# Third edge stage of a graph network kernel: pairs of tiles in plain f32, and the gathered gate part added by an identity product

## The edit

The third edge stage works on two tiles at a time, and the split into high and low parts goes away: the hidden layer, the gate, C and D\_ are products of plain f32 operands. The attributes of two tiles are turned together, one tile in each half of the partitions, and the weights `w1e` and `wge` hold zeros where the other tile's attributes lie. The gate's bank takes, beside the product with `wge`, an identity product of the gathered rows for each tile, in place of VectorE's addition, and ScalarE's sigmoid reads the bank. VectorE makes one-hot matrices four tiles at a time and the messages for a pair; GpSimd keeps only the gathers. The product that adds b2 stays in `float32r` and covers 512 columns and 128 rows.

```diff
-        weh, wel = sb("weh", [P, 2 * D], R32), sb("wel", [P, 2 * D], R32)
-        w2h, w2l = sb("w2h", [P, KC, D], R32), sb("w2l", [P, KC, D], R32)
+        w1e = sb("w1e", [P, 2, D])
+        wge = sb("wge", [P, 2, D])
+        w2s = sb("w2s", [P, KC, D])
         bpg = sb("bpg", [P, 2 * D])
         b2w = sb("b2w", [64, D])
-        b2h = sb("b2h", [64, D], R32)
-        ones_r = sb("ones_r", [64, P], R32)
+        b2h = sb("b2h", [P, 2, D], R32)
+        ones_r = sb("ones_r", [P, P], R32)
...
-        onehot = sb("onehot", [P, U, P], R32)
+        onehot = sb("onehot", [P, U, P])
...
-        attrT = sb("attrT", [P, 2, P], R32)
-        HTh, HTl = sb("HTh", [P, 2, KC, P], R32), sb("HTl", [P, 2, KC, P], R32)
-        gs, msg = xs, st[:, :, :].rearrange("p s n -> p (s n)").rearrange("p (s n) -> p s n", s=MS)
-        mh, ml = sb("mh", [P, MS, D], R32), sb("ml", [P, MS, D], R32)
+        sg = early[:, 2 * D:4 * D].rearrange("p (s n) -> p s n", s=2)
+        sg2 = early[:, 0:4 * D].rearrange("p (s n) -> p s n", s=2)
+        attrT = sb("attrT", [P, 2, 2, P])
+        HT = sb("HT", [P, 2, 2 * D])
+        msg = st
...
-                            pool.wait_ge(e["gs"], c * BODY + j + 1)
+                            pool.wait_ge(e["gp"], c * PAIRS + j // 2 + 1)
...
-                        if L == 2 and not (first and j < LOW_LAG):
-                            message_low(c, j - LOW_LAG)
...
+            def hot_quad(c, i):
+                par, h = i * CH // U, i * CH % U
+                dve.wait_ge(rec_in[i], c * PER[2] + (BEFORE[2] + PER[2]))
+                if h == 0:
+                    dve.wait_ge(rec_in[i + 1], c * PER[2] + (BEFORE[2] + PER[2]))
+                    dst_of = rec[:, par * U * RW:(par + 1) * U * RW].bitcast(F32).rearrange("p (t w) -> p t w", w=RW)[:, :, 2]
+                    V.tensor_tensor(local[:, par, :], dst_of, node0[:, bass.ds(c * BODY + par * U, U)], ALU.subtract)\
+                        .then_inc(located, 1)
+                    dve.wait_ge(located, c * 2 + (par + 1 + TURNS * 2))
+                V.tensor_tensor(onehot[:, h:h + CH, :], lane[:, :].unsqueeze(1).broadcast_to([P, CH, P]),
+                                local[:, par, h:h + CH].unsqueeze(2).broadcast_to([P, CH, P]), ALU.is_equal)\
+                    .then_inc(hot[2], 1)
+            def message(c, p):
+                o = p % 2
+                dve.wait_ge(e["sig"], c * PAIRS + (p + 3))
+                dve.wait_ge(e["core"], c * PAIRS + (p + 3))
+                dve.wait_ge(summed[2], c * PAIRS + (p + 1))
+                V.tensor_tensor(msg[:, o, :], ps[4 + o][:, :], sg2[:, o, :], ALU.mult).then_inc(e["msg"], 1)
+            def add_pair(c, p):
+                dve.wait_ge(summed[2], c * PAIRS + (p + 3))
+                for t in range(2):
+                    j = (2 * p + t) % BODY
+                    b = dve.snap(blk_regs[j], min_val=0, max_val=USED - 1)
+                    dve.wait_ge(done[2], c * BODY + (2 * p + t + BODY))
+                    a = acc_(b)
+                    V.tensor_tensor(a, a, ps[7][:, t * D:(t + 1) * D], ALU.add).then_inc(done[2], 1)
...
+                for p in range(PAIRS):
+                    if not first or p >= SUM_LAG:
+                        if p == SUM_LAG and not first:
+                            load_blocks(0, c)
+                        add_pair(c, p - SUM_LAG)
+                    if p % 2 == 0:
+                        hot_quad(c, p // 2)
+                    if not first or p >= 1:
+                        message(c, p - 1)
...
+            def attr_turned(c, i):
+                act.wait_ge(e["at"], c * RING + (i + 1))
+                act.wait_ge(e["gp"], c * PAIRS + (2 * i + 2))
+                A.activation(attrT[:, i % 2, :, :].rearrange("p t n -> p (t n)"), ps[6][:, 0:2 * P], ACT.Copy)\
+                    .then_inc(e["atc"], 1)
+            def hidden(c, p):
+                act.wait_ge(e["ht"], c * PAIRS + (p + 1))
+                act.wait_ge(e["core"], c * PAIRS + (p + 1))
+                A.activation(HT[:, p % 2, :], ps[p % 2][:, :], ACT.Relu).then_inc(e["relu"], 1)
+            def gate_of(c, p):
+                act.wait_ge(e["gp"], c * PAIRS + (p + 5))
+                act.wait_ge(e["msg"], c * PAIRS + (p + 1))
+                A.activation(sg2[:, p % 2, :], ps[2 + p % 2][:, :], ACT.Sigmoid).then_inc(e["sig"], 1)
+            def act_turn(c, last=False):
+                for p in range(PAIRS):
+                    if p % 2 == 0 and not (last and p == PAIRS - 2):
+                        attr_turned(c, p // 2 + 1)
+                    hidden(c, p)
+                    gate_of(c, p)
...
+            def A(c, i):
+                pe.wait_ge(attr_in[i % RING], (c + (i // RING + 1)) * (16 * CH))
+                pe.wait_ge(e["atc"], c * RING + (i + 1))
                 pe.sem_inc(went_on, 1)
+                for t in range(2):
+                    a = i % RING * CH + 2 * t
+                    last = T_.transpose(ps[6][:, t * P:(t + 1) * P], attr[:, a:a + 2, :].rearrange("p t n -> p (t n)"),
+                                        ident[:, :])
+                last.then_inc(e["at"], 1)
+            def B(c, p):
+                aT = attrT[:, p // 2 % 2, p % 2, :]
+                for t in range(2):
+                    rows_in(2, c, 2 * p + t)
+                pe.wait_ge(e["atc"], c * RING + (p // 2 + 2))
+                pe.wait_ge(e["relu"], c * PAIRS + (p + 1))
+                for t in range(2):
+                    for k in range(KC):
+                        o = ps[p % 2][:, (t * KC + k) * P:(t * KC + k + 1) * P]
+                        T_.matmul(o, G[:, (2 * p + t) % U, k * P:(k + 1) * P], ident[:, :], is_transpose=True,
+                                  start=True, stop=False)
+                        last = T_.matmul(o, w1e[:, t, k * P:(k + 1) * P], aT, start=False, stop=True)
                 last.then_inc(e["ht"], 1)
+                pe.wait_ge(e["sig"], c * PAIRS + (p + 1))
+                T_.matmul(ps[2 + p % 2][:, :], aT, wge[:, :, :].rearrange("p t n -> p (t n)"), start=True, stop=False)
+                for t in range(2):
+                    last = T_.matmul(ps[2 + p % 2][:, t * D:(t + 1) * D], ident[:, :], G[:, (2 * p + t) % U, D:2 * D],
+                                     start=False, stop=t == 1)
+                last.then_inc(e["gp"], 1)
+            def C(c, p):
+                pe.wait_ge(e["relu"], c * PAIRS + (p + 3))
+                pe.wait_ge(e["msg"], c * PAIRS + (p + 1))
+                o = p % 2
+                T_.matmul(ps[4 + o][:, :], ones_r[:, :], b2h[:, :, :].rearrange("p t n -> p (t n)"), start=True, stop=False)
+                for t in range(2):
+                    for k in range(KC):
+                        last = T_.matmul(ps[4 + o][:, t * D:(t + 1) * D], HT[:, o, (t * KC + k) * P:(t * KC + k + 1) * P],
+                                         w2s[:, k, :], start=False, stop=t == 1 and k == KC - 1)
+                last.then_inc(e["core"], 1)
+            def D_(c, p):
+                pe.wait_ge(hot[2], c * RING + (p // 2 + 1))
+                pe.wait_ge(e["msg"], c * PAIRS + (p + 3))
+                pe.wait_ge(done[2], c * BODY + (2 * p + BODY))
+                for t in range(2):
+                    last = T_.matmul(ps[7][:, t * D:(t + 1) * D], onehot[:, (2 * p + t) % U, :], msg[:, p % 2, t * D:(t + 1) * D],
+                                     start=True, stop=True)
+                last.then_inc(summed[2], 1)
...
+                for p in range(PAIRS):
+                    if p % 2 == 0 and not (last and p == PAIRS - 2):
+                        A(c, p // 2 + 1)
+                    B(c, p)
+                    if not first or p >= 1:
+                        C(c, p - 1)
+                    if not first or p >= 2:
+                        D_(c, p - 2)
+            pe.wait_ge(s_ld["parts"], 16 * 7)
```

More of the change, by code:

```diff
@@ L40 @@
 RING = BODY // CH
+PAIRS = BODY // 2
 TURNS = TILES // BODY
@@ L50 @@
 NI = 5
-MS = 4
-SUM_LAG = 4
-LOW_LAG = 5
+SUM_LAG = 3
 LATE = 12
@@ L179, in program @@
         weighted = early[:, 0:U * P].rearrange("p (s n) -> p s n", s=U)
-        onehot = sb("onehot", [P, U, P], R32)
+        onehot = sb("onehot", [P, U, P])
         attr = early[:, U * P:U * P + BODY * DE].rearrange("p (s n) -> p s n", s=BODY)
-        ts, sg = (early[:, k * 2 * D:(k + 1) * 2 * D].rearrange("p (s n) -> p s n", s=2) for k in range(2))
-        attrT = sb("attrT", [P, 2, P], R32)
-        HTh, HTl = sb("HTh", [P, 2, KC, P], R32), sb("HTl", [P, 2, KC, P], R32)
-        gs, msg = xs, st[:, :, :].rearrange("p s n -> p (s n)").rearrange("p (s n) -> p s n", s=MS)
-        mh, ml = sb("mh", [P, MS, D], R32), sb("ml", [P, MS, D], R32)
+        sg = early[:, 2 * D:4 * D].rearrange("p (s n) -> p s n", s=2)
[3 more added lines that the diff above has]
+        msg = st
         ps = [ctx.enter_context(nc.psum_tensor(f"ps{i}", [P, 512], F32)) for i in range(8)]
@@ L218, in program @@
         done = [sem(f"done{L}") for L in range(5)]
```

(125 more changed lines are left out.)

## The computation

```python
src, dst = (edge_index[0], edge_index[1])
ei = jnp.concatenate([x[src], edge_attr], axis=-1)      # 256 + 64 columns
core = jnp.maximum(ei @ W1 + b1, 0.0) @ W2 + b2
gate = jax.nn.sigmoid(ei @ Wg + bg)
msg = gate * core
agg = jax.ops.segment_sum(msg, dst, num_segments=x.shape[0])
out = agg + x
```

## The kernel as it stood

| | us |
|---|---|
| three executions | 8388.62, 8392.98, 8393.28 |
| median | 8392.98 |
| lowest of the three, beside the span of the profiled execution | 8388.62, 8388.8 |
| busy in that span: TensorE / VectorE / GpSimd / ScalarE | 5935.1 / 4873.8 / 5646.8 / 1589.4 |
| busy from 3740 to 5740 us (2000 us): TensorE / VectorE / GpSimd / ScalarE | 1988.87 / 1709.68 / 1389.25 / 1041.43 |

### Its profile

One profiled execution on the slowest core, in us unless ns is written; L12 is line 12 of the kernel. 1 busy time (PEld: TensorE's weight loads), 2 busy tenths in 40 slices (PEclk: granted clock), 3 DMA queues, 4 the chain that ended last, 5 costly groups with the idle time before them and its releaser, 6 DMA issues.

```text
span 8388.8 us, 140131 instructions
## 1 busy us (share of the span) xinstructions
PE 5935.1 (71%) x24740; PEld 3871.8 (46%) x24740; DVE 4873.8 (58%) x13638; ACT 1589.4 (19%) x4697; POOL 5646.8 (67%) x5880
## 2 busy tenths in 40 slices
PE   5999006666635776769999999995566664766662
PEld 2444003333323333338888888884333333333332
DVE  8500005555534555558888888888555556555548
ACT  3544000000010000025555555552000001000002
POOL 0577777777787777717777777775677772777771
PEclk9999557767676766679999999997677767677666
DMA  5454014444513333334444444442333332333341
GB/s 159 148 157 139 3 19 107 107 107 107 96 34 92 106 106 106 106 88 123 124 124 124 123 124 124 124 123 62 116 106 106 106 106 52 106 106 106 106 99 62
DMA packets 805723, 867.91 MB, mean 103 GB/s; under 512 B 580461, under 2 KB 625859, under 8 KB 792759
## 3 DMA queue, kind: packets, MB, share of 16 engines
q0 software_dynamic: 251904, 656.71, 29.6%
q1 hardware_dynamic: 532180, 99.36, 6.4%
q10 hardware_dynamic: 21600, 111.42, 3.4%
HBM read 713.40 MB, written 151.47 MB: 103 GB/s over the span
## 4 chain that ended last, share of the span: by engine, by line
PE 47%; issue 15%; POOL 13%; DMA 12%; DVE 7%; DVEq 5%; SPq 1%; POOLq 0%; ACT 0%; ACTq 0%
PE ps L1287 21%; POOL r_src L469 11%; PE ps L1361 7%; PE ps L1370 3%; PE ps L1362 3%; DMA arena<-t_h,rec 3%; DMA arena<-t_x,rec 3%; DVEq L755 3%; PE ps L1344 2%; DMA arena<-t_y,rec 2%; DMA arena<-t_rel,rec 2%; PE ps L1346 2%; DVE acc L782 2%; POOL arena L493 2%; PE ps L1350 2%
## 5 line engine op out<-in xcount | busy, mean ns | idle before, releaser
L1287 PE MATMUL ps<-arena,onehot 128*128 128x256 f32 (+1 forms) x4992 | 2195.8, 570 | 1295.7 <-DVE onehot L775 435.1
L782 DVE TENSOR_TENSOR acc<-acc,ps 128x256 f32 (+1 forms) x4160 | 1752.4, 421 | 1767.7 <-PE ps L1287 1634.9
L1287 PEld LDWEIGHTS ps<-arena,onehot 128*128 128x128 f32 x4992 | 1166.5, 268 | 2324.0 <-issue 1493.8
L469 POOL DMA_INDIRECT r_src<-scat x800 | 953.1, 1191 | 505.5 <-issue 501.8
L1287 PE MATMUL ps<-arena,early 128*128 128x256 f32 x1664 | 711.2, 558 | 768.2 <-DMA arena<-t_rel,rec 565.3
L493 POOL DMA_INDIRECT arena<-t_pg,rec x832 | 798.6, 960 | 269.4 <-DMA rec<-r_dst 108.6
L775 DVE TENSOR_SCALAR onehot<-lane,rec 128x128 fp32r<-128x128 f32 x2496 | 769.1, 324 | 355.3 <-issue 233.2
L493 POOL DMA_INDIRECT arena<-t_rel,rec x832 | 789.5, 949 | 268.1 <-issue 174.0
L493 POOL DMA_INDIRECT arena<-t_h,rec x832 | 787.9, 947 | 266.1 <-issue 159.9
L493 POOL DMA_INDIRECT arena<-t_y,rec x832 | 788.2, 947 | 258.2 <-issue 159.1
L493 POOL DMA_INDIRECT arena<-t_x,rec x832 | 788.0, 947 | 258.3 <-issue 162.3
(11 more groups left out here) (161 smaller groups left out, 10322.6 us busy)
## 6 DMA issues: line engine op xcount, KB each, us to landing
t_rel<-arena ACTq DMA_DIRECT2D x100, 1024.0 KB, 4.1
rec<-r_dst SPq DMA_DIRECT2D x1664, 3.0 KB
early<-in_edge_attr SPq DMA_DIRECT2D x832, 32.0 KB
arena<-t_rel,rec POOLq DMA_INDIRECT x832, 2.8
arena<-t_h,rec POOLq DMA_INDIRECT x832, 2.7
arena<-t_pg,rec POOLq DMA_INDIRECT x832, 3.4
arena<-t_x,rec POOLq DMA_INDIRECT x832, 2.7
arena<-t_y,rec POOLq DMA_INDIRECT x832, 2.7
```

The source lines that it names most:

```text
L469: pool.indirect_dma_start(out=(r_dst, r_src)[k], in_=r, in_offset=None, out_offset=bass.IndirectOffsetOnAxis(ap=r[:, rw - 1:rw], axis=0))\
L782: V.tensor_tensor(a, a, bank[:, 0:width], ALU.add).then_inc(done[L], 1)
L1287: T_.matmul(ps[j % 4][:, 0:width], rows_of, G[:, j % U, 0:width], start=True, stop=True).then_inc(summed[L], 1)
```

## Forecast, written ahead of the run

TensorE, full in the third edge stage, was taken as the bound: f32 5.33, turns 0.5, bias 0.22 and handovers 0.1 make 6.15 us a pair, 2558 us for 416 against 2000. That adds 558 us: 8950 us, between 8860 and 9070.

## Measured

Slower: a run takes 5.8% more time than it did.

The changed kernel takes 8877.17 us, median of four executions (8876.58 to 8877.42). The kernel before takes 8391.19 us beside it. The ratio is 1.058, 95% interval 1.0565 to 1.0595: slower by 486 us.

A forecast was written before the change was run, and what follows sets the result against it.

The forecast's parts named there:

- TensorE alone sets the length of the third edge stage: Third edge stage: only TensorE's own work counts, busy 100.00 of 100 us; 832 tiles take 2000 us before the change.
- f32 costs about four `float32r` columns: TensorE products: an f32 column costs 1.74 ns against 0.43 ns in `float32r`, so three `float32r` products cost less than one f32.
- the slack of the other engines: Third edge stage: VectorE busy 86.14 and GpSimd 70.62 of 100 us, so taking their splitting away shortens little.
- the price of an f32 column: Taken from the first stage's 800 products in 710.9 us: 1.74 ns; 3072 columns a pair make 5.33 us.
- the 0.5 us a tile of "handovers": Third edge stage before the change: 18 products make about 1.9 of 2.40 us, the rest handovers; after, 0.1 us a pair.
- all that is not f32 (turns, bias, handovers): Third edge stage after the change, each pair: five turns 0.5 us, the bias 0.22 us, handovers 0.1 us.

## Afterwards

### Why the prediction was right, and what in it was wrong

The prediction said slower by 558 us, to 8950, because TensorE alone sets the length of the third edge stage and plain f32 costs it more than the split products. The kernel is slower by 486 us (8391.19 to 8877.17 us), near the lower end of the stated 8860 to 9070, and the whole of it lies in that stage.

**The main cause is TensorE's extra work in a stage where TensorE has no idle time, before or after the change.** A tile takes 2.99 us in place of 2.40. The difference is made up of three steps. The first and the third come each from a run with one thing changed; the second is what lies between those two runs:

- The identity products that add the gathered gate part cost 360 us. With them taken out and the addition put back on VectorE, the changed kernel took 8527.7 us against 8888 (an estimate of its time on that chip, by the ratio). The addition cost the kernel nothing on VectorE, which was busy 101 of 200 us with it.
- Plain f32 in place of the split parts, together with the work in pairs, costs 407 us: 8527.7 us, for the changed kernel without the identity products, against 8120.2 us for the kernel before with its bias product on 128 rows. Those two kernels both add the gate on VectorE and both have the wide bias product. No run separates f32 from the pairs, but the timelines say where the time is: the second product takes 0.16 us a tile more in f32, the sum over destinations 0.20, the gate and the bias 0.13, the hidden layer with the turns of the gathered rows 0.07; turning the attributes of two tiles at once gives back 0.06. That is 0.50 us a tile, 416 us for 832.
- The bias product on 128 rows in place of 64 gives 280 us back: the kernel before with that alone took 8120.2 us against 8400.4.

360 + 407 - 280 = 487 us. The three lie on one chain of kernels from the one before to the changed one, so that the sum comes out by itself and proves nothing; what they show is the size of each step, in that order. The stage's own length, from its first product to its last, shows the same steps without the estimate: 2499 us in the changed kernel, 2139 without the identity products, 1736 in the kernel before with the wide bias product, 2013 in the kernel before.

**That f32 costs about four `float32r` columns was right, and shown.** With the second product alone turned to one `float32r` product, low parts left out, the changed kernel fell to 8363.5 us; four products took 0.47 us in place of 1.73, a ratio of 3.7. Three products of split parts, at 0.11 us each for 256 columns, cost 0.33 us; one f32 product costs 0.43. Fewer instructions are not less work: an f32 product leaves two records and runs about as long as four products in `float32r`. The Trainium skill, page "FP8 and Floating Point Precision", section "TensorE Precision Notes", says that true FP32 takes four passes through the array; this case's trace agrees, 0.43 against 0.11 us.

**That the slack of the other engines would buy nothing was right.** VectorE, ScalarE and GpSimd lost some 2060 us of busy time together, and the stage's TensorE shows 200.00 of 200 us busy.

**The term that was mis-sized is the price of an f32 column.** The prediction took 1.74 ns, from the first stage's busy time divided by its products. From start to start, at the full clock, a column costs 1.68 ns (0.86 us for the gate's 512 in the changed kernel). Over 3072 columns and 416 pairs the difference is 77 us, about the whole of the 73 us by which 8950 us lay too high. The first stage of the kernel before has the same price of 1.68 ns when read from start to start: eight of its products that begin at 603.96 us are recorded with 7.03 us, but the next product starts at 610.83, 6.87 us after them, which is 0.86 us for each. Busy time divided by the count took in the end of each row, which overlaps with the next product; by this row that is most of the 3%.

**The term that had the right size, but for the wrong reason, is the 0.5 us a tile of "handovers".** The prediction put down to handovers what a tile's 2.40 us had over the sum of its 18 products. It let that shrink to 0.1 us a pair because pairs hand over less often, and its sum for all that is not f32 (turns, bias, handovers), 0.82 us a pair, is what is left of the measured 5.98 us after 5.16 us of f32. That agreement was luck: most of the 0.5 us was no handover. In the kernel before, one product of 64 rows stood among products of 128, and the starts around it were 0.20, 0.32 and 0.22 us apart where those of the second product are 0.11. Together these steps are 0.41 us a tile too long. With its operands widened to 128 rows and nothing else, the kernel before took 280 us less, 0.34 us a tile; the steps around that product closed, while those of the second product grew from 0.11 to 0.12, for which no run shows the reason. In the other direction, the changed kernel with that product back on 64 rows took 165 us more, 0.40 us a pair. The width of `ones_r` and `b2h` was in the diff and the forms with "64\*128" were in the trace, and the prediction used neither.

### What to carry to other kernels

Where TensorE is full, count its time in columns times the price of their type, read from start to start, and leave additions on an engine that has slack: the two identity products cost 0.87 us a pair here, the same addition on VectorE nothing on the path. Keep the products of a full stage on the same number of rows: here filling 64 rows up to 128 with zeros cost nothing that the timeline shows, and the lone narrow product had cost 0.34 us a tile. When a change bundles parts, try the small one alone: here the widened bias product by itself would have made the kernel 3.3% faster, while the bundle made it 5.8% slower.

### What the runs showed of the hardware that was not expected

- A single 64-row product among 128-row ones costs the kernel before 0.34 us a tile more than one of 128 rows, three times the 0.11 us of such a product of 256 columns, and the changed kernel 0.40 us a pair more, with 512 columns. The Trainium skill, page "TensorEngine Tiling (Array Packing)", section "Key Properties", says that changing the tiling mode drains TensorE; that the 64-row product is such a change no run shows, but the traces fit it: at the switch in the changed kernel with 64 rows, the weights are loaded only when their product starts (4500.95 and 4501.38 us), and not under the product ahead.
- The turn of the attributes, whose weights have 64 columns ("128\*64"), shows no such step: in the kernel before it starts 0.12 us after its neighbour, and the next product 0.11 us after it. Of the two narrow forms in this kernel, only the one with fewer rows showed a stop.
- Products of 128 columns in the kernel before cost hardly less than those of 256: six of them (two turns and four `float32r` products) take 0.59 us, 0.10 each, against 0.11 us. So f32 raised the price of the hidden layer the least: a turn with two `float32r` products took 0.30 us, a turn with one f32 product takes 0.33 us.
